# Routed experts in 208 tiles for 224, sixteen of them shared by the odd halves of two experts

### Which function is being tuned?

```python
# x: (2, 2048, 256) -> T = 4096 tokens of H = 256; M = 176, E = 32 experts, TOPK = 6, G = 8 groups
scores = sigmoid(xf @ w_router)
sfc = scores + corr_bias
# the best 4 of 8 groups by the sum of their two best, then the best 6 experts of those
_, topk_idx = top_k(masked, TOPK)
topk_w = take_along_axis(scores, topk_idx, axis=1)
combine = zeros((T, E)).at[arange(T)[:, None], topk_idx].add(topk_w)
g = einsum('th,ehm->etm', xf, gate_w)
u = einsum('th,ehm->etm', xf, up_w)
eo = einsum('etm,emh->eth', silu(g) * u, down_w)
routed = einsum('te,eth->th', combine, eo)
shared = silu(xf @ sh_gate_w) * (xf @ sh_up_w) @ sh_down_w
out = x + routed + shared
```

### What was edited?

An expert's rows are counted in halves of 64. Experts with an odd number of halves leave their last half over; two such leftovers share one tile. There are 192 slots for whole tiles and 16 for shared ones, 208 in all, in 26 rounds; tile 4 of each of the first 16 rounds is a shared ("mixed") one. The mixed tile's rows come by two loads of 64 rows, and the token numbers of its second half by a third load, into a tile that is freed when the second half's scatter of the round before has landed. Its matmuls are split into two by output partitions, 0 to 63 with the first expert's weights and 64 to 127 with the second's. A register can address just one expert's weights in place, so the second expert's gate and up and main down weights, and the last 48 rows of both experts' down weights, are copied from SBUF to SBUF by four DMAs from ScalarE's queue at steps 0 to 3 of the round. Its output is added by two scatters, the second half into the other accumulator, and the tiles behind it change sides. The lists of rows and experts are made by more small VectorE steps than before, in three pieces, and are read into their table one block later. In the last part five blocks of sums may be loading instead of four, the last three down products go to banks of their own, and some sums are taken in another order.

```diff
-NTILES = (T * TOPK + E * (P - 1)) // P
...
-NT = -(-NTILES // UNROLL) * UNROLL
+MIXED, MIX_AT = E // 2, 4
+PLAIN = T * TOPK // P
+NT = PLAIN + MIXED
+assert NT % UNROLL == 0 and 2 * P * PLAIN + 2 * P * MIXED >= 2 * (T * TOPK + E * (HALF - 1))
+ROWS_AT, EXPERTS_AT, HALF_ROWS_AT, HALF_EXPERTS_AT = 0, NT, 2 * NT, 2 * NT + 2 * MIXED
+LISTED = 2 * NT + 4 * MIXED
+HALF_ROWS, HALF_WEIGHTS = 2, 4
...
-SUMS = 4
+SUMS = 5
...
+            def lay_lists():
+
+                dve.wait_ge(pool_step, 4)
+                link(nc.vector.tensor_scalar(jj_i[:, 0:1], pos_i[:, 0:1], UNROLL - 1 - MIX_AT, None, ALU.add))
...
+            def count_halves():
+
+                link(nc.vector.tensor_tensor(cnt[:, 0:E], next_row[:], first_row[:], ALU.subtract))
+                link(nc.vector.tensor_scalar(halves_i[:], cnt[:, 0:E], float(HALF - 1), None, ALU.add))
+                link(nc.vector.tensor_scalar(halves_i[:], halves_i[:], 6, None, ALU.logical_shift_right))
+                link(nc.vector.tensor_copy(steps[:, 1, :], halves_i[:]))
...
-            make_table()
+            lay_lists()
             for i, s in EARLY[2:-1]:
                 hidden(i, s, 0)
                 take_output(*before_it(i, s))
-                for n in range(1, 3):
-                    hidden(i, s, n)
                 if (i, s) == EARLY[2]:
-                    read_table()
+                    count_halves()
+                hidden(i, s, 1)
+                if (i, s) == EARLY[2]:
+                    make_table()
+                hidden(i, s, 2)
+            read_table()
...
+                if (i, s) == EARLY[3]:
+                    pe.wait_ge(table_made, 1)
+                    for n, at, few in ((0, ROWS_AT, P), (1, ROWS_AT + P, NT - P), (2, EXPERTS_AT, P),
+                                       (3, EXPERTS_AT + P, NT - P), (4, HALF_ROWS_AT, 2 * MIXED),
+                                       (5, HALF_EXPERTS_AT, 2 * MIXED)):
+                        ins = nc.tensor.matmul(pb[0:1, 7, at:at + few], table[:, n:n + 1], ident[:, 0:few],
+                                               start=True, stop=True)
+                    ins.then_inc(table_turned, 1)
...
+        other_gu = xs[0][:].rearrange("p k t -> p (k t)")[:, 0:KD * WIDE].rearrange("p (k c) -> p k c", k=KD)
+        other_main = xs[0][:].rearrange("p k t -> p (k t)")[:, KD * WIDE:KD * WIDE + D]
+        half_rests = late["half_rests"]
...
+                def one_round(r, first, mixed):
                     for s in range(SLOTS if first else 0, UNROLL):
+                        z = s % SLOTS
+                        if mixed and s == MIX_AT:
+                            rows = [sp.value_load(flat[0:1, bass.ds(HALF_ROWS_AT + h + 2 * r, 1)], min_val=0,
+                                                  max_val=NROWS - P) for h in range(2)]
+                            apart(sp, h_made[s % 2], use(*off(r, s, -SLOTS)) + 1, passed)
+                            sp.dma_start(xe[z][0:HALF, :], rows_d[bass.ds(rows[0], HALF), :]).then_inc(row_loaded[z], 16)
+                            sp.dma_start(xe[z][HALF:P, :], rows_d[bass.ds(rows[1], HALF), :]).then_inc(half_loaded, 16)
+                            if not first:
+                                apart(sp, half_added, 16 * r, passed)
+                            sp.dma_start(other_token[:], rows_d[bass.ds(rows[1], HALF), D - 1:ROW].bitcast(U32))\
+                              .then_inc(half_loaded, 16)
+                            continue
...
+                one_round(0, True, True)
+                with sp.Fori(1, MIXED) as r:
+                    one_round(r, False, True)
+                with sp.Fori(MIXED, ROUNDS) as r:
+                    one_round(r, False, False)
+
                 i, s = blocks[-2]
-                sp.wait_ge(y_ready[s], FREE + i)
+                sp.wait_ge(ye_ready[0], use(MIXED - 1, MIX_AT) + 1)
                 sp.dma_start(xs[s][:], x2nT_d[:, :, (2 * i + s) * SP_TOK:(2 * i + s + 1) * SP_TOK])\
                   .then_inc(xs_loaded[s], 16)
-
-                one_round(0, True)
-                with sp.Fori(1, ROUNDS) as r:
-                    one_round(r, False)
                 for z in range(SLOTS):
                     sp.wait_ge(added[z], 16 * (NT // SLOTS))
+                sp.wait_ge(half_added, 16 * MIXED)
...
+                def one_round(r, first, mixed, turned=0):
                     for s in range(UNROLL):
 
                         z = s % SLOTS
-                        if not (first and s < 2):
-                            apart(pool, added[(s - 2) % SLOTS], 16 * held(*off(r, s, -2)) + 16, passed)
+                        acc = acc_d[(s + turned + (mixed and s > MIX_AT)) % 2]
+                        if mixed and s == MIX_AT + 2:
+                            apart(pool, half_added, 16 * r + 16, passed)
+                        elif not (first and s < 2):
+                            back = 1 if mixed and s == MIX_AT + 1 else 2
+                            apart(pool, added[(s - back) % SLOTS], 16 * held(*off(r, s, -back)) + 16, passed)
                         apart(pool, ye_made[s % 2], use(r, s) + 1, passed)
+                        if mixed and s == MIX_AT:
+                            pool.indirect_dma_start(
+                                acc[:, :], bass.IndirectOffsetOnAxis(ap=token[s][0:HALF], axis=0),
+                                ye[z][0:HALF], None, compute_op=ALU.add).then_inc(added[z], 16)
+                            apart(pool, added[(s - 1) % SLOTS], 16 * held(r, s - 1) + 16, passed)
+                            apart(pool, half_loaded, 16 * HALF_ROWS * (r + 1), passed)
+                            pool.indirect_dma_start(
+                                acc_d[(s + turned + 1) % 2][:, :],
+                                bass.IndirectOffsetOnAxis(ap=other_token[:, 1:2], axis=0),
+                                ye[z][HALF:P], None, compute_op=ALU.add).then_inc(half_added, 16)
+                            continue
                         pool.indirect_dma_start(
-                            acc_d[s % 2][:, :],
+                            acc[:, :],
                             bass.IndirectOffsetOnAxis(ap=token[s][:], axis=0),
                             ye[z][:], None, compute_op=ALU.add).then_inc(added[z], 16)
 
-                one_round(0, True)
-                with pool.Fori(1, ROUNDS) as r:
-                    one_round(r, False)
+                one_round(0, True, True)
+                with pool.Fori(1, MIXED - 1, 2) as r:
+                    one_round(r, False, True, 1)
+                    one_round(r + 1, False, True, 0)
+                one_round(MIXED - 1, False, True, 1)
+                with pool.Fori(MIXED, ROUNDS) as r:
+                    one_round(r, False, False)
...
+                def expert_of(r, h):
+
+                    return act.value_load(flat[0:1, bass.ds(HALF_EXPERTS_AT + h + 2 * r, 1)], min_val=0, max_val=E - 1)
+
+                def half_rest(h, e):
+                    act.dma_start(half_rests[h], wd[0:MR, bass.ds(e, 1), 1, :].rearrange("p o d -> p (o d)"))\
+                       .then_inc(half_weights, 16)
+
+                def one_round(r, first, last, mixed):
                     for s in range(UNROLL):
                         p = s % 2
                         if not (last and s == UNROLL - 1):
                             turned_in(*off(r, s, 1))
                         act.wait_ge(gu_ready[p], use(r, s) + 1)
                         nc.scalar.activation(sg[p][:], pb[:, 2 + p, 0:M + 1], ACT.Sigmoid).then_inc(sg_made[p], 1)
+                        if mixed and s == 0:
+                            e = expert_of(r, 1)
+                            if first:
+                                act.wait_ge(y_ready[early[-1][1]], FREE + early[-1][0] + 1)
+                            else:
+                                apart(act, ye_ready[0], use(r - 1, MIX_AT) + 1, passed)
+                            act.dma_start(other_gu, wgu[:, bass.ds(e, 1), :, :].rearrange("p o k c -> p (o k) c"))\
+                               .then_inc(half_weights, 16)
+                        if mixed and s == 1:
+                            act.dma_start(other_main, wd[:, bass.ds(e, 1), 0, :].rearrange("p o d -> p (o d)"))\
+                               .then_inc(half_weights, 16)
+                        if mixed and s == 2:
+                            half_rest(1, e)
+                        if mixed and s == 3:
+                            half_rest(0, expert_of(r, 0))
...
+                def taken(r, s, mixed=False):
 
                     z = s % SLOTS
                     dve.wait_ge(ye_ready[s % 2], use(r, s) + 1)
                     dve.wait_ge(added[z], 16 * held(r, s))
+                    if mixed and s == (MIX_AT + SLOTS) % UNROLL:
+                        dve.wait_ge(half_added, 16 * r)
...
+                        if mixed and s == MIX_AT:
+                            dve.wait_ge(half_loaded, 16 * HALF_ROWS * (r + 1))
...
```

(124 more changed lines are left out.)

107 lines of the change are left out of this document (59 added, 48 removed).

### Where does the old version spend its time?

One profiled execution on the slowest core, in us unless ns is written; L12 is line 12 of the kernel. 1 busy time (PEld: TensorE's weight loads), 2 busy tenths in 40 slices (PEclk: granted clock), 3 DMA queues, 4 the chain that ended last, 5 costly groups with the idle time before them and its releaser, 6 DMA issues.

```text
span 1054.7 us, 24300 instructions
## 1 busy us (share of the span) xinstructions
PE 1015.6 (96%) x6140; PEld 687.8 (65%) x6141; DVE 567.9 (54%) x1858; ACT 389.5 (37%) x1018; POOL 542.5 (51%) x448
## 2 busy tenths in 40 slices
PE   7999999999999879999999999999999999999997
PEld 6776776767777536566666666666666666666644
DVE  3557676576765655344554544445545454545445
ACT  2444535445354221123343333333333334333310
POOL 2000637356373557416666666666666666666620
PEclk9999999999999999999999999999999999999999
DMA  8223637366373568747667677666677777776679
GB/s 243 62 67 99 200 107 221 119 178 200 104 219 99 182 198 232 221 128 117 121 118 119 119 120 120 118 122 116 119 121 122 118 119 120 119 120 119 98 189 329
DMA packets 147457, 151.93 MB, mean 144 GB/s; under 512 B 15360, under 2 KB 139232, under 8 KB 147424
## 3 DMA queue, kind: packets, MB, share of 16 engines
q0 software_dynamic: 41472, 54.65, 31.0%
q1 hardware_dynamic: 98624, 89.95, 29.3%
q10 hardware_dynamic: 7328, 6.90, 2.5%
HBM read 75.44 MB, written 76.01 MB: 144 GB/s over the span
## 4 chain that ended last, share of the span: by engine, by line
PE 55%; DMA 1%; DVE 1%; issue 0%; SPq 0%; ACT 0%; DVEq 0%
PE banks L1764 25%; PE banks L1773 9%; PE banks L1778 6%; PE banks L1752 6%; PE banks L1790 3%; PE banks L1808 3%; PE banks L1823 2%; DMA acc_d<-ys 0%; DMA wd<-in_L_ffn_down_w 0%; DMA xp<-rows_d 0%; DVE ys L1688 0%; PE banks L1781 0%; SPq L1533 0%; DVE wgu L1706 0%; DVE wgu L1724 0%
## 5 line engine op out<-in xcount | busy, mean ns | idle before, releaser
L1605 POOL DMA_INDIRECT acc_d<-ye,token x224 | 349.2, 1559 | 223.9 <-DMA acc_d<-ye,token 98.3
L259 POOL DMA_INDIRECT rows_d<-xp,slots x192 | 186.2, 970 | 236.5 <-issue 155.1
L1764 PE MATMUL banks<-wgu,xeT 128*128 x896 | 304.3, 462 | 0.0
L1764 PEld LDWEIGHTS banks<-wgu,xeT 128*128 128x128 f32 x896 | 153.5, 191 | 48.6 <-issue 0.2
L1669 DVE COPY token<-xp 128x1 uint32<-128x1 uint32 x224 | 34.5, 154 | 261.4 <-ACT sg L1634 261.4
L1619 ACT ACTIVATE xeT<-banks 128x256 f32<-128x256 f32 x224 | 85.8, 383 | 159.3 <-PE banks L1752 154.5
L1634 ACT ACTIVATE sg<-banks 128x177 f32<-128x177 f32 x224 | 71.5, 319 | 182.7 <-PE banks L1764 182.7
L1773 PE MATMUL banks<-wd,hT 128*128 x448 | 134.1, 381 | 0.0
L948 PE MATMUL banks<-xnT,wqk 128*128 128x256 f32 x512 | 118.0, 382 | 0.0
L1674 DVE SCALAR_TENSOR_TENSOR hp<-hg,sg,banks 128x176 f32<-128x176 f32 x336 | 103.1, 335 | 8.0
L948 PEld LDWEIGHTS banks<-xnT,wqk 128*128 128x128 f32 x512 | 95.1, 190 | 16.8 <-issue 5.2
(11 more groups left out here) (208 smaller groups left out, 1155.8 us busy)
## 6 DMA issues: line engine op xcount, KB each, us to landing
xp<-rows_d SPq DMA_DIRECT2D x224, 128.5 KB
wgu<-acc_d SPq DMA_DIRECT2D x16, 512.0 KB, 8.4
wgu<-in_L_ffn_gate_w SPq DMA_DIRECT2D x16, 352.0 KB
wgu<-in_L_ffn_up_w SPq DMA_DIRECT2D x16, 352.0 KB
wd<-in_L_ffn_down_w SPq DMA_DIRECT2D x112, 48.0 KB
rows_d<-pad_row SPq DMA_DIRECT2D x8, 514.0 KB, 10.1
xt<-in_L_attn_x SPq DMA_DIRECT2D x16, 256.0 KB, 3.5
xr<-in_L_attn_x SPq DMA_DIRECT2D x16, 256.0 KB, 3.7
```

The source lines that it names most:

```text
L259: pool.indirect_dma_start(R["rows_d"][:, :], bass.IndirectOffsetOnAxis(ap=R["slots"][:, p, b * ST + t, k:k + 1], axis=0), R["xp"][p][b][:, ...
L1605: pool.indirect_dma_start(acc_d[s % 2][:, :], bass.IndirectOffsetOnAxis(ap=token[s][:], axis=0), ye[z][:], None, compute_op=ALU.add).then_ ...
L1764: ins = nc.tensor.matmul(pb[:, 2 + p, 0:WIDE], xeT[p][:, k, :], wgu[:, bass.ds(e, 1), k, :].rearrange("p o c -> p (o c)"), start=(k == 0), ...
```

### What were the times without the change?

| | |
|---|---|
| median of 3 runs | 1060.1 us (1059.38 to 1060.22) |
| the profiled execution: its own time | 1056.76 us |
| its span in the profile | 1054.7 us |
| granted TensorE clock, share of full | 0.997 |
| TensorE matmul busy | 1015.6 us (96%) |
| TensorE weight load busy | 687.8 us (65%) |
| VectorE busy | 567.9 us (54%) |
| ScalarE busy | 389.5 us (37%) |
| GpSimd busy | 542.5 us (51%) |
| the loop of 224 tiles | about 459 to 1001 us of the span |

### What happened to the run time?

Run time went up by 6.6%.

| | before | after |
|---|---|---|
| median | 1060.16 us (4 runs) | 1130.5 us (4 runs, 1126.66 to 1132.39) |
| ratio, 95% interval | | 1.0656 (1.0624 to 1.0688) |
| span of the profiled execution | 1054.7 us | 1124.9 us |
| TensorE matmul busy | 96% | 91% |

The kernel is 6.6% slower, by some 70 us. The mean granted clock of its profiled execution is 0.98, for 0.997 before.

What follows compares the result with a forecast made beforehand. The prediction took TensorE to bound the loop where the change acts. Its terms, -38.4 + 5 + 32 + 22 - 2, came to about +18 us, giving 1077 us, range 1046 to 1099.

Steps and rivals of the forecast that it cites:

- the split products: Split matmuls of a mixed tile: column halves run side by side, costing 0.3 us a tile, 5 us.
- Tiles saved: TensorE bounds the loop at 2.40 us a tile, so sixteen tiles fewer remove 38.4 us.
- The wait for the weights: TensorE at tile 4's gate and up, for ScalarE's last copy: about 2 us, 16 times, 32 us.
- an addition: The late token load delays tile 3 and so adds to the wait for the weights; no size given.
- The wait for the tokens: Mixed tile's transposes wait for a token load behind the half scatter before: 1.3 to 2 us, 15 times, some 22 us.
- 2 us less: Tables and tail, outside the loop: change by 2 us or so, entered as -2 in the sum.
- Nine scatters have room: Nine scatters in a round of eight tiles have room beside the token wait; no cost was added.
- The forecast's way to a faster kernel: Copies land within 1.5 us, half scatter in 3: waits under a microsecond each, 1040 us; faster overall given 0.28.

### Why the prediction had the direction right and the size too small

It was forecast that the change makes the kernel slower, by 17 us (its terms add up to 18.6), to 1077 us (1046 to 1099); it took 1130.5, which is 70 us more than before.

**The main cause is the two new waits of TensorE in each mixed round.** In a mixed round, one of the first 16, one tile is shared by two experts. TensorE waits 32.1 us in all for the weight copies and 25.9 us for the token load; that is 58.0 us, and more than the 38.5 us that sixteen tiles fewer save. With both waits taken away (the two small copies issued one and two steps earlier, the token load issued later and no longer waited for by TensorE) the kernel took 1072.5 us, 58 us less, the clock's share included.

**The steps that failed** are one term that was too small, the split products (5 us; they cost 17), and costs that the sum put at nothing: the lower clock behind the waits (some 16 us), the stop where the mixed rounds end (4.8 us), and some 10 us in steps around the copies and the waits. The two waits themselves were foreseen.

**Tiles saved: right.** The loop of before takes 2.405 us a tile from its first mixed position to its end, so 16 tiles are 38.5 us; forecast 38.4.

**The wait for the weights: seen, and its size right in part by luck.** It was put at 2 us a round, 32 us, from the 1.34 us between the sigmoid of tile 3 and the next gate product and from a load's landing time. Measured: 32.1 us. In the round read closest the last copy was issued 0.72 us behind the start of the sigmoid, and TensorE went on 2.78 us after that. But with the token load moved away the same wait was 22.4 us. So almost 10 of the 32.1 us come from the late tokens, which the forecast named as an addition and did not price.

**The wait for the tokens: right, slightly short.** It was put at 22 us, since the load must follow the half scatter of the round before. Measured: 25.9 us.

**The clock: left out of the sum.** The forecast priced idle time as idle time alone. Behind 8 of the 16 waits for the weights the granted clock fell from 2.4 to 1.2 GHz: four gate-and-up products took up to 2.21 us for 1.35, in a window of granted clock 0.69, which mixes the two levels. Behind the 15 waits for the tokens it did not fall. The two steps behind the weight waits are 14.3 us longer in all than in the rounds without a fall, and behind the stop described below one step took 3.64 us for 2.06; together 15.9 us. With the copies alone moved, 39 us went for a wait of 32.1.

**The split products: the term was mis-sized.** It was put at 0.3 us a mixed tile, 5 us, by likeness to the two row groups of the down product. The two column halves do run side by side (both start at 600.36). The Trainium skill, in "TensorEngine Tiling (Array Packing)", under "Key Properties", says that tiles of the array work in parallel but that a change of tiling mode drains the engine; the first half of this agrees with those starts, and a drain by itself was not measured here. What costs is seen step by step. A step is the time from one gate product to the next. In the kernel before, steps of 2.07 and 2.73 us alternate, as this row between the gate products of 700.29 and 705.09 shows:

```profile
702.36 1.35 PE L1764 MATMUL banks<-wgu,xeT 128*128 x4
```

In the kernel after, the mixed tile's own step takes 2.26 us for 2.06 (626.99 to 629.25), the step of its main down product 2.36 for 2.06 (607.03 to 609.39), and the step of its last 48 rows 3.31 for 2.74 (609.39 to 612.70). In the last, the neighbour's 48-row product, which ran beside this one, now runs behind it (611.22 and 611.80). Together 1.07 us, 17 us in 16 rounds. With whole products in their place, in a kernel with neither wait and with one scatter for the mixed tile, the time went from 1054.8 to 1041.4 us, 13.4 us. (The one scatter leaves out the mixed tiles' own token numbers, the whole products leave out the second expert's weights.)

**The loop's change of kind: not seen.** In round 16 (counted from 0), the first without a mixed tile, VectorE waits for the last half scatter in front of all its work, while that scatter has just been started. VectorE idles 5.5 us and TensorE 3.2 us; from one gate product to the next it is 7.6 us for 2.7, so 4.8 us.

Summed: -38.5 + 32.1 + 25.9 + 15.9 + 17.1 + 4.8 = 57.3 of the 70.2 us between the two spans. Another 2.7 us lie outside the loop (its first product starts 1.4 us later, and from its end to the end of the kernel it is 57.9 us for 56.6), where the forecast had 2 us less. The 10 us left are about what three steps of each mixed round take longer beside that. The two that hold the waits are some 7 us longer in all than the idle times in them. The step from tile 1 to tile 2 of a round takes 2.99 us for 2.74, 4 us in all. There ScalarE's copy of the hidden rows stands behind the issue of a weight copy, and TensorE's main down product, which reads those rows, starts 0.27 us behind the hidden transpose (589.52 to 589.79) for 0.11 before (708.34 to 708.45). ScalarE's timeline, then TensorE's:

```profile
588.54 0.54 ACTq L1745 DMA_DIRECT2D xs<-wgu  x1
589.26 0.38 ACT L1721 ACTIVATE hT<-banks 128x256 f32<-128x256 f32 x1 [1.28 <-issue]
...
589.52 0.27 PE L1945 MATMUL banks<-ident,hp 128*128 128x128 f32 x1
589.79 0.69 PE L1921 MATMUL banks<-wd,hT 128*128 x2
```

No run took the copies out of ScalarE's queue, so this cause is read from the timelines and not shown. With whole products, one scatter and neither wait a mixed round still took 20.55 us for 19.2, and the time lay in the steps of tiles 1 and 2, where those copies are issued. Nor did a run try to do without them, by addressing both experts' weights in place.

**"Nine scatters have room": true as it ran, untrue as a limit.** While TensorE waited, the scatters had time. Once both waits were gone, the mixed round stayed at 21.65 us with split products and 21.68 us with whole ones, and VectorE waited 65 and 90 us for scatters to land. With one scatter for two, no stop at round 16 and no token load, the ratio to the kernel before went from 1.0131 to 0.9939 with split products; in the traces 9.8 us of that is the stop, and a round fell by just 0.25 us. With whole products a round fell from 21.68 to 20.55 us. So the two edits gave 58 us together where 39 and 50 were measured apart, in part because the two waits shared some 16 us of idle time and clock, and in part because the scatters became the next limit. What part of the 21.65 us is the number of scatters and what the order that they wait in was not separated.

The forecast's way to a faster kernel, waits under a microsecond and 1040 us, did not come about; even without the waits the kernel takes 1072.5 us.

### What carries over to other kernels?

A change that saves a few per cent of the work of a saturated engine (here 16 tiles of 224) must be priced by the latest thing that each new operation waits for: ask of every added load which event issues it and how long before its use that is, and move its issue ahead by whole steps where there is room. Add to an exposed wait what the clock may take behind it. And before waits are removed, look for the limit right behind them: here, without the two waits, a round stopped at 21.65 us, 2.45 above eight plain tiles, and gains measured one by one (39 and 50 us) did not add up (58). When idle times do not add up to the loss, compare the step from one product to the same product of the next tile: it holds what no idle time shows.

### What did the runs show of the hardware?

- Behind an idle TensorE of about 2 us the granted clock fell in 8 of 16 cases and not in the others, and the length of the wait does not tell them apart: it fell at 1.72 us (703.14) and at 1.99 (600.36), and stayed up at 2.17 (626.99) and 2.43 (678.62). What decides was not found.
- A scatter-add of 64 rows took GpSimd 1.42 us and one of 128 rows 1.56 us, so splitting one in two nearly doubles GpSimd's time for it; in the kernel after the half scatters landed after some 4.0 us (3.1 to 4.2), no sooner than the whole ones of before (3.5 to 4.2, median 3.9).
- A copy of 48 KB from SBUF to SBUF was waited for until 2.78 us behind its issue in the round shown, and each issue held ScalarE's queue for 0.5 to 0.6 us.
- Column halves of 48 by 64 and the neighbour's 48-row product on other rows of the array ran one behind the other (611.22 and 611.80), where two 48-row products of whole width start within 0.01 us of one another in the kernel before.
